# Rows of the norm on ScalarE instead of VectorE in the projection of the heads

**Profiler page.** One profiled execution on the slowest core, in us unless ns is written; L12 is line 12 of the kernel. 1 busy time (PEld: TensorE's weight loads), 2 busy tenths in 40 slices (PEclk: granted clock), 3 DMA queues, 4 the chain that ended last, 5 costly groups with the idle time before them and its releaser, 6 DMA issues. The chain is left out here.

```text
span 3116.4 us, 77742 instructions
## 1 busy us (share of the span) xinstructions
PE 2649.4 (85%) x25776; PEld 2037.0 (65%) x25776; DVE 2527.7 (81%) x4237; ACT 1875.9 (60%) x3239; POOL 2161.0 (69%) x1414
## 2 busy tenths in 40 slices
PE   5999999975777777777777776599999998979989
PEld 4777777753555555555555554477777776767867
DVE  5777777768999999999999998377777775757766
ACT  4666666645556565666566555366666664656655
POOL 2666666645899999999999998466666665721146
PEclk9999999988899999999999999699999999989999
DMA  3000000035111111111111110200000000000000
GB/s 114 1 1 0 0 0 0 1 97 124 46 32 34 30 34 31 31 34 30 31 35 37 35 34 9 108 1 1 0 0 0 0 1 1 0 1 0 0 17 37
DMA packets 85574, 77.01 MB, mean 25 GB/s; under 512 B 62833, under 2 KB 71409, under 8 KB 83953
## 3 DMA queue, kind: packets, MB, share of 16 engines
q1 hardware_dynamic: 83360, 71.35, 8.2%
q10 hardware_dynamic: 2128, 4.62, 0.4%
HBM read 50.76 MB, written 25.17 MB: 24 GB/s over the span
## 5 line engine op out<-in xcount | busy, mean ns | idle before, releaser
L1426 POOL TENSOR_TENSOR heads_e<-heads_e,heads_inverse 128x2048 f32<-128x2048 f32 x256 | 1048.3, 4103 | 95.4 <-ACT heads_inverse L1391 89.0
L1399 ACT ACTIVATE heads_e<-heads_score 128x1024 f32<-128x1024 f32 x512 | 511.2, 1024 | 385.6 <-PE heads_score L1296 372.0
L1350 DVE TENSOR_REDUCE heads_top<-heads_score 128x64 fp32r<-128x1024 f32 x512 | 599.2, 1210 | 11.3 <-PE heads_score L1286 11.3
L1357 DVE TENSOR_REDUCE heads_total<-heads_e 128x128 f32<-128x2048 f32 x256 | 581.5, 2272 | 0.0
L1296 PE MATMUL heads_score<-heads_top,heads_minus 128*128 128x512 f32 x1024 | 364.3, 449 | 132.2 <-DVE heads_top L1350 126.3
L674 POOL TENSOR_TENSOR moea_h_low<-moea_h,moea_h_high 128x512 fp32r<-128x512 f32 x256 | 330.3, 1290 | 210.9 <-ACT moea_h_high L606 210.6
L674 POOL TENSOR_TENSOR moeb_h_low<-moeb_h,moeb_h_high 128x512 fp32r<-128x512 f32 x256 | 330.3, 1290 | 210.1 <-ACT moeb_h_high L606 209.7
L1309 PE MATMUL heads_heads<-heads_e,heads_values 128*32 128x128 f32 x8192 | 291.0, 281 | 115.7 <-ACT heads_heads_out L1381 112.4
L1296 PEld LDWEIGHTS heads_score<-heads_top,heads_minus 128*128 128x128 f32 x1024 | 160.6, 191 | 283.4 <-DVE heads_top L1350 263.9
L1286 PEld LDWEIGHTS heads_score<-heads_queries,heads_keys 128*128 128x128 bf16 x8192 | 266.7, 100 | 113.3 <-issue 74.2
L1286 PE MATMUL heads_score<-heads_queries,heads_keys 128*128 128x64 bf16 x8192 | 304.9, 196 | 32.9 <-DMA heads_queries<-thirds_q 18.7
(11 more groups left out here) (324 smaller groups left out, 6190.1 us busy)
## 6 DMA issues: line engine op xcount, KB each, us to landing
heads_keys<-thirds_k SPq DMA_DIRECT2D x512, 32.0 KB
heads_queries<-thirds_q SPq DMA_DIRECT2D x512, 32.0 KB
thirds_q<-heads_in_thirdsq SPq DMA_DIRECT2D x48, 128.0 KB, 2.3
thirds_k<-heads_in_thirdsk SPq DMA_DIRECT2D x48, 128.0 KB, 2.3
xT<-in_xT SPq DMA_DIRECT2D x16, 256.0 KB, 2.7
x_kept<-xT SPq DMA_DIRECT2D x1, 4096.0 KB, 13.3
heads_kept<-heads_heads_out SPq DMA_DIRECT2D x256, 16.0 KB
heads_out_heads<-heads_kept SPq DMA_DIRECT2D x4, 1024.0 KB, 14.0
```

The lines of the kernel that those rows point to most:

```text
L1350: nc.vector.tensor_reduce(top[half][:, :], score[slot][:, :].rearrange("p (b q) -> p q b", b=BATCH), AX.X, ALU.max).then_inc(top_done, 1)
L1357: nc.vector.tensor_reduce(total[slot % 2][:, :], e[slot][:, :, :, :].rearrange("p a q t -> p q a t"), AX.XY, ALU.add).then_inc(summed, 1)
L1399: nc.scalar.activation(e[c][:, :, half * HALF:(half + 1) * HALF, :], score[slot][:, :].rearrange("p (a t q) -> p a q t", a=BATCH // 2, t=2 ...
L1426: nc.gpsimd.tensor_tensor(e[piece][:, :, :, :], e[piece][:, :, :, :], inverse[piece % 2][:, :].unsqueeze(1).unsqueeze(3).broadcast_to([P, ...
```

**Old kernel.**

| | before |
|---|---|
| median of three runs | 3112.66 us (3109.42 to 3113.92) |
| profiled execution, its own time | 3118.23 us |
| its span | 3116.4 us |
| mean granted TensorE clock | 0.964 of full speed |
| PE, DVE busy | 85%, 81% of the span |
| ACT, POOL busy | 60%, 69% of the span |

**Reference program.**

```python
def _layernorm(x, axis=-1, eps=1e-05):
    m = jnp.mean(x, axis=axis, keepdims=True)
    v = jnp.var(x, axis=axis, keepdims=True)
    return (x - m) / jnp.sqrt(v + eps)

def _L0_attn_ref(x, Wq, bq, Wk, bk, Wv, bv, Wo, bo):
    Q = (x @ Wq.T + bq).reshape(B, S, H, dk)
    K = (x @ Wk.T + bk).reshape(B, S, H, dk)
    V = (x @ Wv.T + bv).reshape(B, S, H, dk)
    ...

x = L0_attn_x
x = x + 0.5 * _L0_ffn_ref(_layernorm(x, axis=-1), ...)
x = x + _L0_attn_ref(_layernorm(x, axis=-1), L0_attn_Wq, L0_attn_bq, ...)
...
```

**Modification.** The rows of the norm in this stage are made by ScalarE, as Identity with a scale and a bias for each partition (`norm_rows_act`), instead of VectorE's subtract and multiply (`norm_rows`). The bias, minus the mean times the scale, is made by GpSimd in two operations (`offset`). GpSimd's `deviation` waits for the rows of the tile before, and VectorE's moments for its offset. The helpers were there before, and another block uses them.

```diff
--- before.py
+++ after.py
@@ -1072,31 +1072,41 @@
                     if x == 0 and not is_last(t):
                         wait(act, v_done, t)
                         norm.cut_high(act, t + 1, 1 - parity)
+                    if x == 0 and in_tiles(t, 2):
+                        norm.norm_rows_act(act, t + 2, parity)
 
             norm.copy_in(act, 0)
+            norm.norm_rows_act(act, 0, 0)
             norm.copy_in(act, 1)
             norm.cut_high(act, 0, 0)
+            norm.norm_rows_act(act, 1, 1)
             over_tiles(act, tile)
 
         @block.gpsimd
         def _(pool):
+            def deviation(t):
+                wait(pool, norm.normed, t)
+                norm.deviation(pool, t)
+                norm.offset(pool, t)
+
             def tile(t, parity):
                 if in_tiles(t, 2):
-                    norm.deviation(pool, t + 2)
+                    deviation(t + 2)
                 for x in range(2):
                     pool.wait_ge(second_done[x], t + 1)
                     nc.gpsimd.tensor_tensor(thirds[x][parity][:, 2, :], rest[x][:, :],
                                             thirds[x][parity][:, 1, :],
                                             ALU.subtract).then_inc(third_done[x], 1)
 
-            norm.deviation(pool, 0)
-            norm.deviation(pool, 1)
+            deviation(0)
+            deviation(1)
             over_tiles(pool, tile)
 
         @block.vector
         def _(dve):
             def tile(t, parity):
                 if in_tiles(t, 2):
+                    dve.wait_ge(norm.offset_done, t + 2)
                     norm.moments(dve, t + 2)
                     norm.aggregate(dve, t + 2)
                 for x in range(2):
@@ -1111,8 +1121,6 @@
                                           rest[x][:, :]).then_inc(second_done[x], 1)
                     if x == 0 and not is_last(t):
                         norm.cut_low(dve, t + 1, 1 - parity)
-                    if x == 0 and in_tiles(t, 2):
-                        norm.norm_rows(dve, t + 2, parity)
                 dve.wait_ge(v_done, t + 1)
                 dve.wait_ge(x_saved, 16)
                 dve.wait_ge(norm.x_copied, t + 1)
@@ -1121,9 +1129,9 @@
                                         ALU.add).then_inc(v_added, 1)
 
             for t in range(2):
+                wait(dve, norm.offset_done, t)
                 norm.moments(dve, t)
                 norm.aggregate(dve, t)
-                norm.norm_rows(dve, t, t)
             norm.cut_low(dve, 0, 0)
             over_tiles(dve, tile)
```

**Effect.** The edit cost 0.85% of the run time.

The changed kernel takes 3140.24 us in the median (3137.41 to 3142.11, four runs) against 3113.29 us (3109.42 to 3118.27, four runs): 27 us more, ratio 1.0085 with a 95% interval of 1.0067 to 1.0102. It is slower.

What follows compares the result with a forecast made beforehand. The prediction took a chain through VectorE and GpSimd to bound the stage; with ScalarE's rows and activations of k in it, a tile takes 8.2 us instead of 6.26, some 30 us more in all: 3143 us, range 3134 to 3153.

Steps and rivals of the forecast that it cites:

- closed chain: In this stage, one tile's 6.26 us run as a loop through VectorE and GpSimd, which the change does not shorten.
- ScalarE's queue: In-order ScalarE makes rows of tile t+2 before tile t's two activations of k, adding those activations, 1.27 us, to the loop.
- four terms: One tile: rows 1.38, activations of k 1.27, split to power 4.94, GpSimd operations 0.53, hand-overs about 0.1; 8.2 us.
- GpSimd's pair: Two added GpSimd operations between the power's end and the next rows, forecast at 0.53 us a tile.
- The count of tiles: Fourteen tiles in the loop at 2.0 us more, 28 us; two tiles ahead of it about 0.6 us each.
- strongest opposite case: Activations of k don't hold the tile; VectorE's work sets 4.6 us, saving 23 us, 3090 us; chance of faster 0.04.

**Why the prediction was right.**

The forecast was 3143 us, and 3140 us was measured, by the mechanism that it gave: the rows stand in ScalarE's queue ahead of the activations of k, and VectorE waits.

- It said that a closed chain bounds this stage and not VectorE's work, though VectorE was nearly full. Shown for the changed kernel: VectorE's busy share of thirteen tiles fell from 92% to 55%, and these tiles became 25 us longer.
- It said that ScalarE's queue puts the two activations of k into the chain (the rows of one tile to the rows of the next), because the rows of a later tile stand ahead of them. Shown, and **the main cause**: VectorE's wait for these activations went from 0.4 us to over 45 us in the stage. With the rows behind the activations of k alone the kernel took 3126.2 us, 14 us less than the changed kernel, and with the copy of the next tile's columns also moved out from behind the rows 3117.1 us, 23 us less, where the kernel before takes 3113 us and the change cost 27 us. The copy moved alone changed nothing (3143.6 us, 8.18 us a tile against 8.19): while k was held, the time of the copy was covered.
- The Trainium skill, PSUM — Partial Sum Buffer, section "Engine vs sequencer instructions", says that the queues of ScalarE, VectorE and GpSimd are strict FIFO. The trace agrees: ScalarE sat idle for 1.79 us in front of the rows, while the product of k, whose activations came next in its queue, had been ready since 709.81.
- It added up one tile from four terms. For the rows it had 1.38 us, and they took 1.38 us (711.49 to 712.87). For the activations of k it had 1.27 us and 0.1 us of hand-over, and 1.37 us passed from the rows to the split of k (712.87 to 714.24). From the split to the power's end it had 4.94 us, and it was 5.00 us. For GpSimd's pair it had 0.53 us; it was 0.48 us from the power's end to the rows, and with the pair left out the tile was 0.44 us shorter (3134.7 us). The sum was 8.2 us, and 8.19 us were measured.
- The count of tiles came out by luck. It took fourteen steps of 2.0 us and 1.2 us ahead of the loop; there are thirteen steps, of 1.94 us, 25.2 us. From the stage's first copy to the third tile's rows it became 0.7 us longer, and from the last rows to the next stage's first load 1.2 us, which the sum did not have: the activations and the split of a last k stand behind the last rows there. Together it is 27.0 us, against 26.95 us in the medians.
- Its strongest opposite case was that VectorE's remaining 4.6 us of work set the tile. This was far off: even with the rows behind the activations of k and the copy early the tile took 6.59 us.

The Trainium skill, Perfetto Trace Analysis, section "Optimizing Scalar/DVE Operations", says that moving work to ScalarE may make sense where VectorE is saturated. In this stage VectorE was 92% busy and the move cost 27 us; the measurement decides. The busy share doesn't say whether something urgent stands behind the place in the other queue into which the work is moved.

**What to carry to other kernels.**

Before moving an operation to another engine, write down what stands behind it in the new queue and who waits for that; an operation that waits for a third engine belongs behind work that is ready. Look for the closed chain from one tile's operation to the same one of the next tile and add up its parts: this gave 8.2 us where the busy times would have allowed 4.6. A long wait in the list proves no cost, since a second path may end at the same time; take the first path away and the second appears (the copy: 0 us, then 9 us).

**What the runs showed of the hardware.**

- Operations of VectorE and GpSimd are longer beside each other. In the kernel with both moves of ScalarE's queue, the cast of k took 1.41 us instead of 0.43 us when GpSimd's subtract of 1.15 us had begun 0.02 us earlier, and the split took 1.63 us instead of 0.69 us behind one that had begun 0.07 us earlier: VectorE's operation ends 0.28 us after GpSimd's in the one case and 0.54 us in the other. The other way round, GpSimd's add of 128x4 took 0.55 us when a VectorE subtract of 0.66 us had begun 0.16 us earlier (709.03 in the changed kernel), and 0.20 us in the first block with VectorE idle (310.00). The Trainium skill, SBUF — State Buffer, section "SBUF: two separate sides", says that the two share a port pair as an exclusive lock: a GpSimd operation, or a VectorE operation that has two inputs in SBUF or runs in a 2-port mode, holds it for the whole instruction if it starts first. The split, which has two inputs in SBUF, agrees with it; whether the cast runs in such a mode no run here shows. GpSimd's power does not agree so simply: VectorE's subtract for the low part, which has two inputs in SBUF too, took its usual 0.69 us from 709.24 inside the power of 1.19 us that had begun at 708.99 (kernel before). A better order on one engine can thus bring two others into step against each other; here it delayed the moments where the split was stretched, and not where the cast was.
- The granted TensorE clock, in shares of 2.4 GHz, fell from 0.89 over the thirteen tiles before to 0.73 after, with TensorE busy for 63% of the stretch instead of 68%. These are means of stretches at 2.4 and at 1.2 GHz: the turn takes 0.66 us where the profile gives 1.00 and 1.09 us where it gives 0.50 (705.38 and 711.74 in the kernel before). The slower turns cost nothing while k was held: with the copy moved early the mean clock was lower still (0.69 from 664 to 755 us, 0.73 in the changed kernel) and the tile the same. In the kernels where the turn holds the next tile it is part of the chain.
- The four rows of 128 columns hold ScalarE for 1.38 us until its next activation (711.49 to 712.87), and they held VectorE for 1.28 us until its next operation (703.96 to 705.24). The move made the operation itself 0.1 us longer a tile; most of the 27 us comes from its place in the queue.
